# Sixteen expert units ahead of the routing, and token weights read back from memory with repeated rows

## The chip, the cores and the metric

The kernel runs on one core of a Trainium2 chip. Its time is device microseconds (us) of one launch. TensorE multiplies matrices, VectorE and ScalarE work on tiles of on-chip memory, GpSimd does so too but can't read TensorE's output banks, SyncE issues transfers. Each engine runs its own instructions in program order and waits on semaphores for the others.

## The reference, cut to what matters

`x` has 2048 tokens of 256 features. Three layers follow each other, the mixture-of-experts layer once more at the end in this kernel's order (`attention`, `experts`, `linear attention`, `experts`); each adds its result to `x` after a layer norm of its input. The change is in the experts:

```python
router_probs = softmax(x @ gate_weight.T)              # 32 experts
router_top_value, router_indices = top_k(router_probs, 8)
routing_weights = router_top_value / sum(router_top_value)
...                                                    # secondary experts move to a similar primary one
combine = sum(one_hot(rerouted_indices, 32) * routing_weights[..., None], axis=1)   # tokens x 32
def expert_step(y, params):                            # for each of the 32 experts, 96 features wide
    wgu, wd, cw = params
    g, u = split(x @ wgu.T, 2, axis=-1)
    h = silu(g) * u
    y = y + h @ wd.T * cw[:, None]
```

Only the last line needs the token's weight `cw`. All experts are computed for all tokens.

## The kernel before, in words

The inner features of all experts, 32 x 96 = 3072, are laid out as 24 tiles `j` of 128 (`JT`), the tokens as 4 blocks `b` of 512 (`NB`). A **unit** is one tile for one block, so an experts stage has 96 units, `n` = 4j + b, and the kernel has two such stages (`moe_stage`). All numbers go as a high and a low part (`fp32r`), and each product takes three matmuls.

For each unit TensorE makes the gate and the up product (`gate_and_up`, 12 matmuls of 512 columns, L920), then spreads the tokens' weights over the 128 features of the tile by one matmul with a 0/1 matrix (`weights`, L935), then makes the output of the unit before (`outputs`, 12 matmuls of 256 columns, L946). The chain of a unit runs over the other engines: ScalarE takes silu of the gate (L967), VectorE multiplies by up (L1000) and by the spread weights (L1003), ScalarE rounds to the high part (L980), GpSimd subtracts to get the low part (L895). VectorE also adds the output to the residual (L992). GpSimd splits the next tile's weights in three pieces of two instructions (L826, L828). There is one output bank pair (`out_ps`) and two banks each for gate, up and spread weights. The output matmuls of the first turn multiply zeros and add nothing.

Ahead of the units stands the routing: layer norm, logits (L1117, L1106), softmax, top 8 and their indices (L1221, L1224), one-hot (L1228), turned one-hot (L1128), similarity rows (L1135), products and their sums (L1244, L1249 on VectorE for half of the tokens, L1142 on TensorE for the other half), a row of small VectorE instructions (L1257 to L1268), the weighted one-hot (L1271) and its sums (L1150, L1279), three bf16 parts of them (L1284, L1287), turned (L1155). Two units (`EARLY = 2`) have their gate, up and silu made between L1142 and L1150. The order is the written program order of each engine. Between the linear-attention stage and the second experts stage `clear_stage` sets semaphores back on GpSimd while all engines wait.

Of the kernel before, what the change touches and what calls it, by code (L numbers as in the profile page):

```python
# [48 lines left out]
class Shared:  # L49


    def __init__(self, nc, ctx):
        self.made = {}
# [7 lines left out]
    def sem(self, name):  # L61

        if name not in self.made:
            self.made[name] = self.new_sem(name)
        return self.made[name]


def clear_stage(nc, S, prefixes):

    block_ctx = ExitStack()  # L70
    with block_ctx:
        block = block_ctx.enter_context(nc.Block())

        @block.gpsimd
        def _(pool):
            for name, sem in S.made.items():
                if name.split("_")[0] in prefixes:
                    pool.sem_clear(sem)


# [711 lines left out]
class Experts:  # L792


    PIECES = 3

    def __init__(self, nc, S, ctx, name, places, w_in, sel_in):
        sb = lambda n, shape, dt: ctx.enter_context(nc.sbuf_tensor(f"{places}_{n}", shape, dt))
        sem = lambda n: S.sem(f"{name}_{n}")
        NWJ = 2 * KC * P + DM  # L800
        self.DOWN = slice(2 * KC * P, NWJ)
        self.raw = raw = [sb(f"raw{i}", [P, NWJ], FP32) for i in range(2)]
        self.Wh = Wh = [sb(f"w_hi{i}", [P, NWJ], F32R) for i in range(2)]
        self.Wl = Wl = [sb(f"w_lo{i}", [P, NWJ], F32R) for i in range(2)]
        self.zeros = zeros = sb("zeros", [P, KC * P], FP32)
        self.sel = sel = [sb(f"select{i}", [NC * NE, P], BF16) for i in range(2)]
        self.Hh = Hh = [sb(f"inner_hi{i}", [P, TB], F32R) for i in range(2)]
        self.Hl = Hl = [sb(f"inner_lo{i}", [P, TB], F32R) for i in range(2)]
        self.raw_loaded = raw_loaded = [sem(f"raw_loaded{i}") for i in range(2)]
        self.sel_loaded = sel_loaded = [sem(f"select_loaded{i}") for i in range(2)]  # L810
        self.piece_hi, self.w_split, self.inner_lo = piece_hi, w_split, inner_lo = sem("piece_hi"), sem("w_split"), sem("inner_lo")
        PIECES = self.PIECES

        def load(sp, j, i):
            sp.dma_start(raw[i][:, :], w_in[bass.ds(j, 1), :, :].rearrange("j p n -> (j p) n")).then_inc(raw_loaded[i], 16)

        def load_sel(sp, j, i):
            sp.dma_start(sel[i][:, :], sel_in[bass.ds(j, 1), :, :].rearrange("j p n -> (j p) n")).then_inc(sel_loaded[i], 16)

        def split(pool, piece, l, i):  # L820

            cols = slice(piece * KC * P, (piece + 1) * KC * P)
            count = l * (2 * PIECES) + (PIECES * i + piece + 1)
            if piece == 0:
                pool.wait_ge(raw_loaded[i], l * 16 + 16)
            pool.tensor_tensor(Wh[i][:, cols], raw[i][:, cols], zeros[:, :], ALU.add).then_inc(piece_hi, 1)  # L826
            pool.wait_ge(piece_hi, count)
            pool.tensor_tensor(Wl[i][:, cols], raw[i][:, cols], fp(Wh[i][:, cols]), ALU.subtract).then_inc(w_split, 1)  # L828

        def prefetch(sp):  # L830
            for i in range(2):
                load(sp, i, i)
                load_sel(sp, i, i)

        def prepare(pool):

            pool.memset(zeros[:, :], 0.0)
            for z in (Hh[1], Hl[1], Wh[1], Wl[1]):
                ins = pool.memset(fp(z[:, :]), 0.0)
            ins.then_inc(inner_lo, 1)  # L840
# [10 lines left out]

# [926 lines left out]
```

## Time and profile before

| | us |
|---|---|
| median of 3 runs | 3196.9 (3196.64 to 3213.08) |
| the profiled execution | 3199.39 |
| its span, first to last instruction | 3197.6 |
| busy: TensorE, VectorE, ScalarE, GpSimd | 2900.6, 2169.8, 1607.2, 1278.5 |
| first experts stage | from about 1901 to 2408 |
| second experts stage | from about 2686 to the end |

The mean granted clock of TensorE is 0.967 of its full speed. A stage's times in the trace are counted from the first instruction. Where an instruction ends a wait, the row names it behind an arrow. A busy time of TensorE is that of pipelined matmuls: rows that start 0.23 us apart can each be shown with 0.39 us.

### The profile page before, as it was taken

What the parts mean: (1) busy time and instruction counts of PE and PEld (TensorE: products, weight loads), DVE (VectorE), ACT (ScalarE), POOL (GpSimd) and SP (SyncE); (2) the same over time, 40 slices, a digit from 0 to 9 for tenths busy, and PEclk for the clock granted to TensorE, in tenths of its full rate; (3) what the DMA queues carried; (4) which work ended last, traced back from release to release, by engine and by line L of the source; (5) the groups of instructions that cost most, each with busy time, mean ns of one, the idle gap of its engine ahead of it and who ended that gap; (6) DMA issues with size and microseconds to landing.
All of it is one profiled execution on the core that took longest, in us unless ns stands there. A gap on an engine that the chain in (4) does not pass through costs nothing. (4 is left out here: it accounts for less than half of the span.)

```text
span 3197.6 us, 41942 instructions
## 1 busy us (share of the span) xinstructions
PE 2900.6 (91%) x14914; PEld 1905.1 (60%) x14914; DVE 2169.8 (68%) x2792; ACT 1607.2 (50%) x2185; POOL 1278.5 (40%) x928
## 2 busy tenths in 40 slices
PE   5999999999999999999999976999997664799999
PEld 3555555555555555555555545888886653688887
DVE  7676666677666667666776657555556997755555
ACT  3667666767766776667677641222222202122222
POOL 5333443333343334333334321555552470255554
PEclk9999999999999999999999988999998777899999
DMA  2898888898888988888988850000001001000001
GB/s 71 159 165 162 152 161 160 145 170 163 147 161 159 162 155 160 162 147 158 168 155 156 160 103 4 23 26 21 26 11 45 14 27 33 6 27 21 26 21 37
DMA packets 1096749, 321.96 MB, mean 101 GB/s; under 512 B 1073424, under 2 KB 1085200, under 8 KB 1096208
## 3 DMA queue, kind: packets, MB, share of 16 engines
q1 hardware_dynamic: 1096592, 319.86, 53.1%
q8 instruction: 99, 1.62, 0.2%
q14 instruction: 58, 0.48, 0.1%
HBM read 47.16 MB, written 4.19 MB: 16 GB/s over the span
## 5 line engine op out<-in xcount | busy, mean ns | idle before, releaser
L389 POOL TENSOR_TENSOR a_exponentials_lo<-a_exponentials,a_exponentials_hi 128x1024 f16<-128x1024 f32 x128 | 272.9, 2132 | 1141.5 <-ACT a_exponentials_hi L610 1141.5
L610 ACT ACTIVATE a_exponentials_hi<-a_exponentials 128x2048 f16<-128x2048 f32 x256 | 488.7, 1909 | 9.1
L895 POOL TENSOR_TENSOR me_inner_lo<-mr_e_inner,me_inner_hi 128x512 fp32r<-128x512 f32 x192 | 248.3, 1293 | 530.0 <-ACT me_inner_hi L980 530.0
L679 DVE TENSOR_REDUCE a_halfmax<-a_scores_front 128x1 f32<-128x1024 f32 x256 | 312.7, 1221 | 204.8 <-PE a_scores_front L454 204.4
L462 PE MATMUL a_out<-a_turned_hi,a_values_hi 128*128 128x512 f16 x1056 | 402.6, 381 | 1.0 <-DVE residual L729 1.0
L462 PE MATMUL a_out<-a_turned_hi,a_values_lo 128*128 128x512 f16 x1056 | 401.1, 380 | 0.0
L679 DVE TENSOR_REDUCE a_halfmax<-a_scores_back 128x1 f32<-128x1024 f32 x256 | 313.4, 1224 | 102.3 <-PE a_scores_back L454 93.3
L600 ACT ACTIVATE a_exponentials<-a_scores_front,a_negmax 128x1024 f32<-128x1024 f32 x256 | 284.1, 1110 | 169.3 <-DVE a_negmax L684 169.3
L980 ACT ACTIVATE me_inner_hi<-mr_e_inner 128x512 fp32r<-128x512 f32 x192 | 121.6, 633 | 438.0 <-DVE mr_e_inner L1003 438.0
L697 DVE TENSOR_TENSOR a_exponentials_lo<-a_exponentials,a_exponentials_hi 128x2048 f16<-128x2048 f32 x129 | 295.0, 2287 | 0.9 <-ACT a_exponentials_hi L610 0.9
L600 ACT ACTIVATE a_exponentials<-a_scores_back,a_negmax 128x1024 f32<-128x1024 f32 x256 | 283.7, 1108 | 0.0
L390 POOL TENSOR_TENSOR a_exponentials_lo<-a_exponentials,a_exponentials_hi 128x1024 f16<-128x1024 f32 x128 | 273.2, 2135 | 0.0
L992 DVE TENSOR_TENSOR residual<-residual,mr_comb_ps 128x1024 f32<-128x1024 f32 x194 | 236.8, 1221 | 47.1 <-PE mr_comb_ps L946 47.1
L946 PE MATMUL mr_comb_ps<-me_w_hi,me_inner_hi 128*128 128x256 f32 x776 | 257.6, 332 | 5.9 <-POOL me_inner_lo L895 3.8
L454 PE MATMUL a_scores_back<-a_keys_hi,a_queries_hi 128*128 128x512 f16 x512 | 195.5, 382 | 60.8 <-ACT a_exponentials L600 60.8
L462 PE MATMUL a_out<-a_turned_lo,a_values_hi 128*128 128x512 f16 x1056 | 238.7, 379 | 0.0
L920 PE MATMUL mr_sim_rows<-normed_hi,me_w_hi 128*128 128x512 f32 x576 | 226.7, 394 | 0.9 <-DVE mr_candidates L1252 0.9
L920 PE MATMUL mr_sim_rows<-normed_lo,me_w_hi 128*128 128x512 f32 x576 | 226.4, 393 | 0.0
L920 PE MATMUL mr_sim_rows<-normed_hi,me_w_lo 128*128 128x512 f32 x576 | 224.0, 389 | 0.0
L967 ACT ACTIVATE mr_e_silu<-mr_sim_rows 128x512 f32<-128x512 f32 x192 | 114.8, 598 | 216.4 <-PE mr_sim_rows L920 216.4
L946 PE MATMUL mr_comb_ps<-me_w_hi,me_inner_lo 128*128 128x256 f32 x776 | 221.6, 286 | 0.0
L946 PE MATMUL mr_comb_ps<-me_w_lo,me_inner_hi 128*128 128x256 f32 x776 | 221.1, 285 | 0.0
(293 smaller groups left out, 6552.7 us busy)
## 6 DMA issues: line engine op xcount, KB each, us to landing
me_raw<-in_experts_w SPq DMA_DIRECT2D x48, 384.0 KB, 3.1
a_codes<-in_wqkv_codes SPq DMA_DIRECT2D x18, 385.5 KB, 4.5
a_scales<-in_wqkv_scales SPq DMA_DIRECT2D x18, 384.0 KB, 4.4
a_turned_hi<-a_exponentials_hi SPq DMA_TRANSPOSE x256, 4.8
a_turned_lo<-a_exponentials_lo SPq DMA_TRANSPOSE x256, 4.5
a_out_codes<-in_wo_codes SPq DMA_DIRECT2D x17, 128.0 KB, 3.0
a_out_scales<-in_wo_scales SPq DMA_DIRECT2D x17, 128.0 KB, 3.4
residual<-in_x SPq DMA_DIRECT2D x4, 512.0 KB, 5.3
```

What stands on the lines that cost most here:

```text
L389: pool.tensor_tensor(El[t][:, 0:HALF], E[t][:, 0:HALF], Eh[t][:, 0:HALF], ALU.subtract)
L390: pool.tensor_tensor(El[t][:, HALF:], E[t][:, HALF:], Eh[t][:, HALF:], ALU.subtract).then_inc(e_lo_pool, 1)
L454: mm = pe.matmul(bank[:, c * TB:(c + 1) * TB], q[qq][:, t * P:(t + 1) * P], k[hh][:, cols], start=(q is Qh and k is Kh), stop=(q is Ql))
L462: mm = pe.matmul(obank[:, :], (Vh if v == "h" else Vl)[hv][:, kt, :], (Th if e == "hi" else Tl)[qv][:, kt, :], start=(i == 0), stop=(i == ...
L600: act.activation(E[t % 2][:, keys], half_of(t, half), ACT.Exp, bias=negmax[:, t:t + 1], scale=SCALE, accum_out=rowsum[qq][:, t, half:half ...
L610: act.activation(Eh[t % 2][:, :], E[t % 2][:, :], ACT.Copy).then_inc(e_hi, 1)
L679: dve.tensor_reduce(halfmax[:, t, half:half + 1], half_of(t, half), AX.X, ALU.max).then_inc(half_ready, 1)
L697: dve.tensor_tensor(El[i][:, :], E[i][:, :], Eh[i][:, :], ALU.subtract).then_inc(e_lo_dve, 1)
L895: pool.tensor_tensor(Hl[q][:, :], h[q][:, :], fp(Hh[q][:, :]), ALU.subtract).then_inc(inner_lo, 1)
L920: mm = pe.matmul(bank[q], w[i][:, cols], x[:, c, block_of(b)], start=(c == 0 and k == 0), stop=(c == KC - 1 and k == 2))
L946: mm = pe.matmul(out_ps[:, t, :], g[q][:, cols], w[i][:, DOWN], start=(k == 0), stop=(k == 2))
L992: dve.tensor_tensor(x, x, out_ps[:, :, :], ALU.add).then_inc(out_added, 1)
```

## The change: what it does

- **Early units.** Sixteen units (tiles 0 to 3) have gate and up made during the routing, in between its TensorE work (`early`). Their silu and a copy of up are kept in SBUF for all sixteen (`X.silu`, `X.up`); GpSimd multiplies the two (L1022 of the new kernel). Gate and up of units 0 and 1 of the remaining 80 are also made there (`first_inner`).
- **Double units.** After the routing, 16 steps each make the output of one early unit and one ordinary unit in one accumulation (`double_outputs`, 24 matmuls), and 64 ordinary steps follow. Two output bank pairs are used in turn.
- **Token weights.** They are no longer cut in bf16 parts and spread by a matmul. The fp32 sums are turned, written to memory (`combine`, 32 rows of 2048) and read back by SyncE with each expert's row repeated over the features of a tile (`load_weights`). VectorE's second multiply then has both inputs in SBUF.
- **Routing.** Both halves of the similarity sums are VectorE's; TensorE's sums of L1142 are gone.
- **Semaphores.** The clearing is done by GpSimd at the start of the linear-attention stage and of the first experts stage; the block of its own is gone. GpSimd's clearing of inner and weight buffers (L839) is gone.

The diff, cut to its core:

```diff
@@ hybrid_block
         for i in range(2):
-            if i == 1:
-                clear_stage(nc, S, ("mn", "mr", "me"))
...
+            combine = nc.dram_tensor(f"weights_by_expert{i}", (NE, TOK), FP32).ap()
+            moe_stage(nc, S, "mr", f"mr{i}", a["gate_w"], a["similarity"], a["notdiag"], a["iota"], a["experts_w"],
+                      combine, out if i else None, () if i else ("a", "n1"))
@@ linear_stage
         def _(pool):
+            S.clear(pool, ("mn", "mr", "me"))
@@ Experts
+    EJ = 4
+    EU = EJ * NB
+    SPL = 2 * NB
@@ SyncE
+            def load_weights(j, where, cols=slice(0, TOK), landed=None):
+                first = (j * P) // FF
+                cut = (first + 1) * FF - j * P
+                for e, f0, f1 in ((first, 0, cut), (first + 1, cut, P)):
+                    sp.dma_start(room[f0:f1, where, cols], combine[e:e + 1, cols].broadcast_to(
+                        [f1 - f0, cols.stop - cols.start])).then_inc(landed or X.cw_loaded[where], 16)
...
+            for h in range(2):
+                cols = slice(h * HALF * P, (h + 1) * HALF * P)
+                sp.wait_ge(comb_stored, 2 * (h + 1))
+                sp.dma_start(combine[:, cols], by_row[0:NE, cols]).then_inc(X.comb_saved[h], 16)
+            for h in range(2):
+                cols = slice(h * HALF * P, (h + 1) * HALF * P)
+                sp.wait_ge(X.comb_saved[h], 16)
+                for j, where in ((0, early_place(0)), (EJ, place(EJ))):
+                    load_weights(j, where, cols, X.cw_first if h == 0 else None)
+            load_weights(1, early_place(1))
+            load_weights(EJ + 1, place(EJ + 1))
@@ GpSimd
-            for z in (Hh[1], Hl[1], Wh[1], Wl[1]):
-                ins = pool.memset(fp(z[:, :]), 0.0)
+            split_early(0)
+            split_early(1)
+            for u in range(EU):
+                pool.wait_ge(X.early_stored, u + 1)
+                pool.tensor_tensor(X.silu[:, u, :], X.silu[:, u, :], X.up[:, u, :], ALU.mult).then_inc(X.early_step, 1)
+                if u % NB == NB - 1 and u // NB + 2 <= EJ:
+                    split_early(u // NB + 2)
+            for m in range(EU):
+                early_low(m)
+                low(m, m % 2)
...
@@ TensorE
-                pe.matmul(comb_ps[q], sel[i][:, :], combine[:, block_of(b)], start=True, stop=True).then_inc(comb_made, 1)
-            for e in range(NE):
-                mm = pe.matmul(cand_ps, S.ident[:, :], by_sec[0].rearrange("p s t k e -> p (s t k) e")[:, :, e],
-                               start=(e == 0), stop=(e == NE - 1))
+            for u in range(0, 4):
+                early(u)
+            pe.wait_ge(sim_ready, 1)
+            turn_hot(0)
+            early(4)
+            similar_rows(0)
+            turn_hot(1)
+            early(5)
+            early(6)
+            similar_rows(1)
+            for u in range(7, EU):
+                early(u)
+            first_inner(0)
             pe.wait_ge(weighted_ready, 1)
             for k in range(TOPK):
                 mm = pe.matmul(comb0_ps, S.ident[:, :], weighted[0][:, :, k, :], start=(k == 0), stop=(k == TOPK - 1))
             mm.then_inc(comb0_made, 1)
+            turn_weights(0)
+            first_inner(1)
+            turn_weights(1)
+            pe.wait_ge(comb_stored, 4)
+            for m in range(EU):
+                double_outputs(m)
+                n = m + 2
+                j = EJ + n // NB
+                inner(n, n % 2, j % 2, n % NB, PIECES * j)
@@ VectorE
+            dve.wait_ge(comb0_made, 1)
+            dve.tensor_copy(comb[:, tiles(0), :].rearrange("p t e -> p (t e)"), comb0_ps).then_inc(comb_ready, 1)
+            dve.tensor_reduce(comb[:, tiles(1), :], weighted[1].rearrange("p t k e -> p t e k"), AX.X, ALU.add).then_inc(comb_ready, 1)
...
+                silu_up(m, m % 2)
+                if m == 0:
+                    dve.wait_ge(X.cw_first, 64)
...
+                dve.wait_ge(X.early_step, m + 1)
+                dve.tensor_tensor(X.silu[:, m, :], X.silu[:, m, :], room[:, where, block_of(b)], ALU.mult).then_inc(X.early_ready, 1)
+                dve.wait_ge(X.up_used, m + 1)
+                dve.tensor_tensor(X.h[m % 2][:, :], X.h[m % 2][:, :], room[:, place(EJ + j), block_of(b)],
+                                  ALU.mult).then_inc(X.inner_ready, 1)
```

How the instructions stand now. On TensorE, in the routing of the first experts stage, these rows follow the last logits before (`mr_hot_ps` and `mr_sim_rows` are output banks, L920 is the gate product of the first unit):

```order
1118 L1106 MATMUL mr_logits<-identity_sb,mr_logits_by_expert 128x32 x8
1119 L1128 MATMUL mr_hot_ps<-mr_identity_bf,mr_onehot 128x128 x8
1120 L1128 MATMUL mr_comb_ps<-mr_identity_bf,mr_onehot 128x128 x8
1121 L1135 MATMUL mr_sim_rows<-mr_similarity_parts,mr_onehot_turned 128x128 x48
1122 L1142 MATMUL mr_logits<-mr_product,identity_sb 128x128 x32
1123 L920 MATMUL mr_sim_rows<-normed_hi,me_w_hi 128x512
```

and these now (`mr_banks` are the eight output banks, L1060 is gate and up of the early units, 48 rows stand between the first and the turned one-hot at 1167):

```order
1118 L1053 MATMUL mr_banks<-identity_sb,mr_weights_by_feature 128x32 x8
1119 L1060 MATMUL mr_banks<-normed_hi,mr_e_w_hi 128x512
1166 L1060 MATMUL mr_banks<-normed_hi,mr_e_w_lo 128x512
1167 L1141 MATMUL mr_banks<-mr_identity_bf,mr_weights_by_feature 128x128 x8
1168 L1060 MATMUL mr_banks<-normed_hi,mr_e_w_hi 128x512
1180 L1152 MATMUL mr_banks<-mr_similarity_parts,mr_weights_by_expert 128x128 x24
1181 L1141 MATMUL mr_banks<-mr_identity_bf,mr_weights_by_feature 128x128 x8
```

Four units of gate and up now stand ahead of the turned one-hot, one between its first half and the first similarity rows, and the 32 sums of L1142 are gone.

On GpSimd, from the clearing of zeros to the first unit's low part, the rows before are:

```order
118 L837 MEMSET me_zeros 128x256
119 L839 MEMSET me_inner_hi 128x512
120 L839 MEMSET me_inner_lo 128x512
121 L839 MEMSET me_w_hi 128x768
122 L839 MEMSET me_w_lo 128x768
123 L826 TENSOR_TENSOR me_w_hi<-me_raw,me_zeros 128x256
124 L828 TENSOR_TENSOR me_w_lo<-me_raw,me_w_hi 128x256
```

and now, behind twelve split instructions of tiles 0 and 1 (L1022 is the multiply of an early silu by up, L984 and L986 the split, L995 and L999 the two low parts of a double unit):

```order
132 L1022 TENSOR_TENSOR mr_e_early_silu<-mr_e_early_silu,mr_e_early_up 128x512 x4
133 L984 TENSOR_TENSOR mr_e_w_hi<-mr_e_raw,mr_e_zeros 128x256
134 L986 TENSOR_TENSOR mr_e_w_lo<-mr_e_raw,mr_e_w_hi 128x256
153 L1022 TENSOR_TENSOR mr_e_early_silu<-mr_e_early_silu,mr_e_early_up 128x512 x4
154 L995 TENSOR_TENSOR mr_e_early_inner_lo<-mr_e_early_silu,mr_e_early_inner_hi 128x512
155 L999 TENSOR_TENSOR mr_e_inner_lo<-mr_e_inner,mr_e_inner_hi 128x512
156 L984 TENSOR_TENSOR mr_e_w_hi<-mr_e_raw,mr_e_zeros 128x256
157 L986 TENSOR_TENSOR mr_e_w_lo<-mr_e_raw,mr_e_w_hi 128x256
```

Sixteen multiplies of two SBUF tiles and 24 more split instructions now stand on GpSimd in the time of the routing, in which it had nothing before, and a double unit has two low parts.

On VectorE the second multiply reads an output bank before (`mr_hot_ps`, here the spread weights):

```order
402 L1000 TENSOR_TENSOR mr_e_silu_up<-mr_e_silu,mr_sim_rows 128x512
403 L1003 TENSOR_TENSOR mr_e_inner<-mr_e_silu_up,mr_hot_ps 128x512
404 L992 TENSOR_TENSOR residual<-residual,mr_comb_ps 128x1024
```

and now the weights read back into SBUF (`mr_weights_by_feature`), twice in a double unit:

```order
391 L1380 TENSOR_TENSOR mr_e_inner<-mr_e_silu,mr_banks 128x512
392 L1401 TENSOR_TENSOR mr_e_early_silu<-mr_e_early_silu,mr_weights_by_feature 128x512
393 L1403 TENSOR_TENSOR mr_e_inner<-mr_e_inner,mr_weights_by_feature 128x512
```

The two multiplies by weights have both inputs in SBUF.

## Rows read from the trace of the kernel before

**Rows 1.** Second experts stage, two stretches: length; PE, PEld, DVE, ACT, POOL; PEclk; DMA.
```profile
2682.00:2765.00 83.00, 44.50 (x250) 38.01 (x250) 64.56 (x177) 19.69 (x31) 7.93 (x13) 0.78 0.06 19
2765.00:3197.00 432.00, 423.87 (x2396) 356.89 (x2396) 250.23 (x289) 118.04 (x191) 223.06 (x234) 0.99 0.08 25
```

**Rows 2.** Chain that ended last, in order of time: start, us, what.
```profile
2732.55 14.33 PE mr_logits L1142 x64
...
2767.67 2.58 PE mr_comb_ps L946 x12
...
2780.70 1.44 PE mr_comb_ps L946 x12
2782.13 2.75 PE mr_sim_rows L920 x12
2785.11 1.44 PE mr_comb_ps L946 x12
...
3190.07 2.94 PE mr_comb_ps L946 x12
```

**Rows 3.** Timeline of one unit, VectorE, ScalarE, GpSimd: start, us, instruction, idle before.
```profile
2022.34 0.69 DVE L1003 TENSOR_TENSOR mr_e_inner<-mr_e_silu_up,mr_sim_rows 128x512 f32<-128x512 f32 x1
2023.06 0.63 ACT L980 ACTIVATE me_inner_hi<-mr_e_inner 128x512 fp32r<-128x512 f32 x1 [2.27 <-DVE mr_e_inner L1003]
2023.22 1.22 DVE L992 TENSOR_TENSOR residual<-residual,mr_comb_ps 128x1024 f32<-128x1024 f32 x1 [0.19 <-PE mr_comb_ps L946]
2023.77 1.30 POOL L895 TENSOR_TENSOR me_inner_lo<-mr_e_inner,me_inner_hi 128x512 fp32r<-128x512 f32 x1 [1.61 <-ACT me_inner_hi L980]
2025.02 0.74 POOL L826 TENSOR_TENSOR me_w_hi<-me_raw,me_zeros 128x256 fp32r<-128x256 f32 x1
2025.84 0.74 POOL L828 TENSOR_TENSOR me_w_lo<-me_raw,me_w_hi 128x256 fp32r<-128x256 f32 x1
```

**Rows 4.** Timeline of TensorE in the second routing.
```profile
2711.71 0.44 PE L1106 MATMUL mr_logits<-identity_sb,mr_logits_by_expert 32*128 32x32 f32 x4 [0.32 <-ACT mr_logits_by_expert L1166]
2723.05 1.01 PE L1128 MATMUL mr_hot_ps<-mr_identity_bf,mr_onehot 128*128 128x128 bf16 x8 [10.91 <-DVE mr_onehot L1228]
...
2725.99 4.43 PE L1135 MATMUL mr_sim_rows<-mr_similarity_parts,mr_onehot_turned 128*128 128x128 bf16 x48
...
2754.88 3.72 PE L1150 MATMUL mr_sim_rows<-mr_product,identity_sb 128*128 128x256 f32 x16 [1.81 <-DVE mr_product L1271]
```

**Rows 5.** Timeline of VectorE in the second routing.
```profile
2720.61 4.49 DVE L1228 TENSOR_TENSOR mr_onehot<-mr_indexf,mr_iota 128x2048 bf16<-128x2048 f32 x2
...
2727.62 9.66 DVE L1244 TENSOR_TENSOR mr_product<-mr_sim_rows,mr_onehot 128x512 f32<-128x512 f32 x16 [1.50 <-PE mr_sim_rows L1135]
2737.31 4.42 DVE L1249 TENSOR_REDUCE mr_candidates<-mr_product 128x128 f32<-128x4096 f32 x1
...
2747.30 0.42 DVE L1257 TENSOR_REDUCE mr_best<-mr_candidates 128x64 f32<-128x256 f32 x1
...
2752.53 4.49 DVE L1271 TENSOR_TENSOR mr_product<-mr_onehot,mr_coef 128x2048 f32<-128x2048 bf16 x2
2757.06 3.62 DVE L1279 TENSOR_REDUCE mr_comb<-mr_product 128x256 f32<-128x2048 f32 x1
```

**Rows 6.** DMA issues of the whole run: KB each, median us to landing.
```profile
me_raw<-in_experts_w SPq DMA_DIRECT2D x48, 384.0 KB, 3.1
...
l_tables<-in_cos SPq DMA_DIRECT2D x1, 1024.0 KB, 6.6
```

**Rows 7.** Timeline of GpSimd at the start of the linear-attention stage.
```profile
2415.59 3.95 POOL L1407 TENSOR_TENSOR l_w_lo<-l_w,l_w_hi 128x1792 fp32r<-128x1792 f32 x1
```

**Rows 8.** Timeline of VectorE at the same place, and at the second layer norm.
```profile
2415.77 3.79 DVE L143 TENSOR_TENSOR n_rsd_square<-n_rsd 128x8 f32<-128x8 f32 x1
2419.60 0.17 DVE L144 TENSOR_TENSOR n_rsd_square<-n_rsd_square,n_var_eps 128x8 f32<-128x8 f32 x1
...
2685.84 2.71 DVE L130 BATCH_NORM_STATS2 mr_n_stats<-residual 128x6 f32<-128x256 f32 x8 [4.04 <-PEq L71]
```

More of the change, by code:

```diff
@@ L1055, in moe_stage @@
[L1055 to L1061 removed]
+        by_row = sb("weights_by_expert", [P, TOK], FP32)
@@ L1062, in moe_stage @@
+        turned_ps = [banks[0:NE, 6:8, :].rearrange("p k n -> p (k n)"), banks[0:NE, 4:6, :].rearrange("p k n -> p (k n)")]
+        norm = Norm(nc, S, ctx, "mn", f"{places}_n", product.rearrange("p (t d) -> p t d", d=DM),
+                    [banks[:, b, :] for b in range(NB)])
         gate_loaded, loaded = sem("gate_loaded"), sem("loaded")
@@ L1096, in _, with round_ @@
             pool.tensor_tensor(gl[:, :, :], gate[:, :, :], fp(gh[:, :, :]), ALU.subtract).then_inc(gate_ready, 1)
-            experts.prepare(pool)
-            work.gpsimd(pool)
+            pool.memset(X.zeros[:, :], 0.0).then_inc(X.zeros_ready, 1)
+            pool.wait_ge(X.zeros_ready, 1)
+            split_early(0)
[8 more added lines that the diff above has]
+                low(m, m % 2)
+                j, b = EJ + m // NB + 1, m % NB
+                if m == PIECES - 1:
+                    split(b, j % 2, PIECES * j + b)
+                else:
+                    split_next(m, b, j % 2, j // 2 + 1, PIECES * j)
+            def round_(l, last):
+                for i in range(SPL):
+                    n = l * SPL + (EU + i)
+                    low(n, i % 2)
+                    b, t = i % NB, i // NB
+                    if not (last and t == 1):
+                        split_next(n, b, 1 - t, l + (EJ + 1 + t), l * (2 * PIECES) + PIECES * (2 * EJ + 1 + t))
+            with pool.Fori(0, LOOPS - 1) as l:
+                round_(l, False)
+            round_(LOOPS - 1, True)
         @block.tensor
@@ L1107, in turn_logits, with gate_or_up, early @@
                 return mm
+            def gate_or_up(half, bank, i, b):
+                for c in range(KC):
+                    cols = slice((half * KC + c) * P, (half * KC + c + 1) * P)
+                    for k, (w, x) in enumerate(((X.Wh, S.xh), (X.Wh, S.xl), (X.Wl, S.xh))):
+                        mm = pe.matmul(bank, w[i][:, cols], x[:, c, block_of(b)],
+                                       start=(c == 0 and k == 0), stop=(c == KC - 1 and k == 2))
+                return mm
+            def early(u):
+                j, b = u // NB, u % NB
+                if b == 0:
+                    pe.wait_ge(X.w_split, PIECES * j + 2)
+                if u >= 2:
+                    pe.wait_ge(X.early_silu, u - 1)
+                gate_or_up(0, gate_ps[u % 2], j % 2, b).then_inc(X.early_gate, 1)
+                if u >= 2:
+                    pe.wait_ge(X.early_stored, u - 1)
+                gate_or_up(1, up_ps[u % 2], j % 2, b).then_inc(X.early_up, 1)
@@ new lines, in _, with round_ @@
+            first_inner(1)
[4 more added lines that the diff above has]
+                n = m + 2
+                j = EJ + n // NB
+                inner(n, n % 2, j % 2, n % NB, PIECES * j)
+            def round_(l, last):
+                for i in range(SPL):
+                    n = l * SPL + (EU + i)
+                    unit_outputs(n, i % 2, i // NB, i % NB, l * (2 * PIECES) + PIECES * (2 * EJ + i // NB))
+                    k = i + 2
+                    if not (last and k >= SPL):
+                        inner(n + 2, i % 2, (k // NB) % 2, k % NB, l * (2 * PIECES) + PIECES * (2 * EJ + k // NB))
```

558 lines of the change are left out of this document (283 added, 275 removed).

## The prediction, made before the run

> **What bounds the kernel now.** I read three views in this order. The busy time by stretches shows two kinds of time in an experts stage [rows 1]: 432 us of units in which TensorE is busy 424, at a granted clock of 0.99, and 83 us of norm and routing in which it is busy 44.5 at 0.78. Only removed TensorE work shortens the first; the second can take TensorE work in its holes. The chain that ended last says the same [rows 2]: one output group of 12 matmuls (1.44 us) and one gate and up (2.75) after the other, and in the routing one long TensorE piece, the 14.33 us of L1142. From 2780.70 to 2785.11 a unit takes 4.41: 1.44 + 2.75 and 0.22 to 0.23 for the spread of the weights (L935). The timeline of a unit shows how far the other engines are behind TensorE [rows 3]: from VectorE's weighting at 2022.34 to the end of GpSimd's low part at 2025.07 it is 2.73 us, and with the multiply by up ahead of it about 3.5 from the last up product. The next output group starts 4.2 us after that product. So 0.7 us are spare, in every unit. The first experts stage has the same program; I take it as equal.
>
> **1. The spreading matmul goes.** 192 times 0.22 = 42 us of TensorE, all on the path [rows 2]. A unit has then 2.75 + 1.44 = 4.19, a double one 5.63. What is late next: the chain of 3.5 against 4.19 leaves 0.6. TensorE stays the bound if the weighting, which now reads the weights from SBUF, isn't held up.
>
> **2. VectorE against GpSimd.** The row to go by is in the linear stage: a product of two SBUF tiles of 8 columns, 0.17 us when alone, took 3.79 when issued 0.18 after a GpSimd subtraction of 3.95, and ended with it [rows 7, 8]. The add of residual and output bank, on the other hand, takes its 1.22 across the start of GpSimd's low part [rows 3]. So an instruction with one input in a bank passes, one with two SBUF inputs waits for the GpSimd instruction in flight. The weighting is now of the second sort. In an ordinary unit GpSimd runs from 1.43 after the weighting's start to 4.24 (2026.58 - 2022.34) [rows 3], and the next weighting comes 4.19 after it: 0.05 late, three times in a row, then a unit without a split. Worst 0.15, under the 0.6 spare: price nothing. In a double unit GpSimd has two low parts and a split, 1.43 + 2 x 1.29 + 1.56 = 5.57 against 5.63: nothing, with nothing to spare there. If the cover were gone, a unit would wait for a whole split instruction, 0.74.
>
> The Trainium skill's page "SBUF — State Buffer", section "SBUF: two separate sides", calls this an exclusive lock: a VectorE instruction with two SBUF inputs and a GpSimd one that reads SBUF exclude each other for the whole instruction. By that rule the change moves work from the safe to the locked sort in 160 of 160 steps; without the rule the sum above is the same less 0.15 us of one unit. The trace agrees (3.79 against 0.17).
>
> **3. Gate and up of 18 units in the routing.** The second stage's logits are turned at 2712.15 [rows 4]. From there TensorE has 16 early units and one first inner one, 17 x 2.75 = 46.8; the two turnings of the one-hot 2 x 1.0 and the similarity rows 4.4 [rows 4], together 53.2, so it comes to the sums of L1150 at 2765.3. It was idle or on L1142 there before, with 5.5 us of two units. These follow directly on the logits' matmuls, so I take the 2.75 of full clock; the price of half clock is with the rivals.
>
> Is VectorE ready by 2765.3? One-hot of the first half at 2722.9; rows back at about 2729; eight products 4.83 and a sum 4.42 to 2738.7 (similarity rows of the second half come at 2737.8, hidden); again 4.83 + 4.42 to 2748.0; the small row from L1257 to L1271, 2752.53 - 2747.30 = 5.2, to 2753.3; weighting of the first half 2.25, 2755.6 [rows 5]. That is 9.7 early. Removing L1142 costs VectorE one sum of 4.42 and its waits. Now GpSimd is beside it with 16 multiplies of 1.29 and 18 split instructions of 0.74 in this window. About 18 VectorE instructions of two SBUF inputs (one-hot, small row, weighted) can each meet one. Low end 0, high end 18 x 1.29 = 23 us; nearest row, one wait per split instruction of 0.74 in the small row and 1.3 at the large ones, some 9 to 10. I take 9.5: just hidden by the 9.7. At the high end it would show 13 per stage.
>
> GpSimd's own lateness only matters for tiles 2 to 4, whose splits have 5 to 8 us before TensorE asks; nothing.
>
> **4. The way of the weights.** They go through memory now. From 2765.3: sums of the first half 3.7 [rows 4], copy 0.4 and sum 3.6 on VectorE [rows 5], turning 1.0, two ScalarE stores 1.2: 2775.5. First inner unit 1 lies beside it. SyncE issues the second save, then four reads one behind the other, 2.2 us by my estimate, 2777.7. They bring 1 MB. Landing: between 3.1 us for 384 KB and 6.6 for 1024 KB [rows 6]; rows of repeated source are not shown in the trace; I take 4.5: 2782.2. Then one early weighting 0.7, high part 0.63, two low parts 2 x 1.29, 0.3 of gaps: the first double output starts at S = 2786.5, which leaves TensorE idle for ten to eleven microseconds after about 2775.5. What queues behind this wait on VectorE is only the next units; on SyncE the further reads, needed 2 and 4 units later.
>
> **5. After S.** 94 output groups of 1.44 and 78 gate and up of 2.75 end with the last up product at S + 349.9; chain 3.5, last group 2.94 as before [rows 2]; 1.4 for a first double group at the lower clock (before, the first group after the wait took 2.58 instead of 1.44): S + 357.8 = 3144.3. Before: 3190.07 + 2.94 = 3193.0. Gain 48.7 per stage, 97.4 for two.
>
> **6. The block of clearing.** VectorE's first statistics of the second stage waited 4.04 for the other engines [rows 8]. With the block gone a stage still starts with a short meeting of the engines, for which I leave 0.3: gain 3.7 (between 0 and 4). GpSimd's clearing ahead of the first experts stage delays gate weights that are wanted 15 us later; nothing, at worst 4. Layer norm: the clearing of buffers on GpSimd goes, twelve split instructions come, each up to 0.4 against small VectorE instructions; between -2 and +4 per stage, I take 0.
>
> **Sum.** 97.4 + 3.7 = 101. The profiled execution's 3199.4 gives 3098.3; the median of the runs shown is 2.5 lower, the forecast for a median is 3096.
>
> **The rivals.**
> - *VectorE sets the end of the routing.* If its waits come to 15 to 23 instead of 9.5, or the layer norm costs its 4, S is 6 to 17 later in each stage: 3108 to 3130. For it: GpSimd is busy nine tenths of the time while it splits. Against: it waits for early units in between.
> - *The unit doesn't reach 4.19.* Double units have 0.06 between GpSimd's 5.57 and 5.63. If each step waited 0.2, 160 steps give 32: about 3128. Against: the waits sit in the 0.6 spare.
> - *It is slower: the repeated rows come too slowly.* Each tile needs 1 MB in four units, 16.8 us. It decides from 19 us per MB upward (the 101 us of gain are 0.6 per step, 2.5 per tile on top of 16.8). At 26 us for 1 MB, 40 tiles have 9.2 more: 368 - 101 gives about 3465, at 20 us about 3225. For it: no row of before reads one row to many partitions. Against: 1 MB in 6.6 [rows 6] leaves a factor of 2.5.
> - *The clock.* If TensorE ran the 17 early units at 1.2 GHz, half of full speed, they would take 47 more per stage and eat the gain: about 3190, the same as before. Against: the clock in the units is 0.99 [rows 1], and only in holes lower.
> - *More gain.* TensorE's hole before S is shorter (landing 3.1) and the norm gains: 3082 to 3092.
>
> **How the numbers follow.** Forecast 0.5, VectorE late 0.24, unit not reached 0.08, slow rows 0.04, clock 0.03, more gain 0.11. What a measurement can tell from no change is 0.5%, 16 us: faster ends at 3181. Faster 0.93, same 0.03, slower 0.04. The predicted time is 3096; the range goes from 3076 to 3132.
>
> **What would show it.** In the profile after: L1142's sums and L935 gone, ordinary units 8.4 us per two, double ones 5.6. TensorE busy with few holes from the logits to 2765, then one hole of about 10 us before the first group of 24, which VectorE's wait for the DMA ends. The small VectorE instructions of the routing show 0.7 to 1.3 instead of 0.3. GpSimd busy about 40 us in the routing. Wrong would be: TensorE waiting for GpSimd's low parts in every unit, a PEclk of 0.5 in the early units, or VectorE waiting for the weights of later tiles.

## The result, and the profile after

| | us |
|---|---|
| the changed kernel, median of 4 runs | 3418.39 (3417.66 to 3421.11) |
| the kernel before, beside it, 4 runs | 3198.09 (3196.64 to 3213.08) |
| ratio, 95% interval | 1.0679 [1.0647, 1.0712] |
| span of the profiled execution, mean granted clock | 3416.3, 0.959 |

It is 6.8% slower; forecast was 3% faster. The first things to read of the page are its busy times and the shares of the chain that ended last:

```profile
PE 2902.0 (85%) x14570; PEld 1895.8 (55%) x14570; DVE 2170.4 (64%) x2706; ACT 1605.3 (47%) x2221; POOL 1390.4 (41%) x952
issue 7%; PE 5%; POOL 5%; DVE 1%; ACT 0%; DMA 0%; POOLq 0%; SPq 0%; ACTq 0%; DVEq 0%
```

TensorE is busy as long as before (2902.0 against 2900.6), and no other engine has much more to do than before: GpSimd 112 us more. What has grown by 217 us is the part of TensorE's span in which it stands idle. The busy time by stretches of the second experts stage says where (length; PE, PEld, DVE, ACT, POOL; PEclk; DMA): from the first early unit to the first output group, then the sixteen double steps, then ordinary steps. The column to read first is the one behind the length, TensorE's busy time; the number behind POOL is the granted clock.

```profile
2823.00:2895.00 72.00, 58.66 (x312) 47.98 (x312) 58.79 (x103) 28.16 (x45) 43.86 (x36) 0.93 0.20 56
2895.00:3058.00 163.00, 117.26 (x585) 104.37 (x586) 66.06 (x63) 25.66 (x47) 69.07 (x57) 0.83 0.24 59
3058.00:3400.00 342.00, 269.32 (x1457) 218.94 (x1456) 159.94 (x181) 67.78 (x122) 159.80 (x149) 1.00 0.22 58
```

In [rows 1] TensorE filled 424 of 432 us of units. Here it fills 117 of 163 and 269 of 342, in the part that I had taken as safe; the routing, which I had feared for, is near the forecast (72.2 us from the first early unit to the first output group, 2823.00 to 2895.20, where the prediction had 74.4 from the logits). The chain of waits of the same stage (start, us, what):

```profile
2823.00 11.11 PE mr_banks L1060 x48
...
2895.20 4.36 PE mr_banks L1097 x24
...
2966.42 4.57 PE mr_banks L1097 x24
2976.81 4.51 PE mr_banks L1097 x24
...
3409.97 1.71 PE mr_banks L1097 x12
```

From 2966.42 to 2976.81 a double step (one gate and up; L1097 x24 is the two output groups in one) takes 10.4 us (10.2 on average over the eight from 2895.20), where the forecast had 5.63. The waits (engine, what waits, for whom: us in total, times, longest) name two that matter:

```profile
ACT mr_e_silu L1224 <- PE mr_banks L1060: 837.1, 156, 8.7
...
PE mr_banks L1097 <- POOL mr_e_inner_lo L999: 199.4, 134, 13.0
```

TensorE waits for GpSimd's low part 134 times in 160 steps, which the prediction had listed as the sign that it was wrong. GpSimd isn't slow: it starts late. The timeline of one ordinary step shows why. The output group that starts it is that of unit n; unit n+1's weighting (L1386) is done at 3142.20, and its high part (L1229) has to follow (a number in brackets is how long the engine stood idle before the row, and what ended that):

```profile
3141.41 0.79 DVE L1386 TENSOR_TENSOR mr_e_inner<-mr_e_inner,mr_weights_by_feature 128x512 f32<-128x512 f32 x1
...
3141.71 0.39 PE L1097 MATMUL mr_banks<-mr_e_w_hi,mr_e_inner_hi 128*128 128x256 f32 x1 [1.20 <-POOL mr_e_inner_lo L999]
...
3144.84 0.60 ACT L1224 ACTIVATE mr_e_silu<-mr_banks 128x512 f32<-128x512 f32 x1 [4.53 <-PE mr_banks L1060]
...
3145.33 0.62 ACT L1229 ACTIVATE mr_e_inner_hi<-mr_e_inner 128x512 fp32r<-128x512 f32 x1
...
3146.03 1.26 POOL L999 TENSOR_TENSOR mr_e_inner_lo<-mr_e_inner,mr_e_inner_hi 128x512 fp32r<-128x512 f32 x1 [4.37 <-ACT mr_e_inner_hi L1229]
...
3147.43 0.38 PE L1097 MATMUL mr_banks<-mr_e_w_hi,mr_e_inner_hi 128*128 128x256 f32 x1 [1.27 <-POOL mr_e_inner_lo L999]
```

ScalarE stands idle for 4.53 us and starts L1229 three microseconds after its input was there. What it waits for is not L1229's input but the gate of unit n+2 (L1224), which stands ahead of L1229 in its program. ScalarE's program in the double steps of the changed kernel (L1257 and L1229 the two high parts, L1224 the silu of the unit after next):

```order
318 L1257 ACTIVATE mr_e_early_inner_hi<-mr_e_early_silu 128x512
319 L1229 ACTIVATE mr_e_inner_hi<-mr_e_inner 128x512
320 L1224 ACTIVATE mr_e_silu<-mr_banks 128x512
321 L1257 ACTIVATE mr_e_early_inner_hi<-mr_e_early_silu 128x512
322 L1229 ACTIVATE mr_e_inner_hi<-mr_e_inner 128x512
```

The kernel before has silu n and then high n, in turn (L967 is the silu, L980 the high part):

```order
281 L967 ACTIVATE mr_e_silu<-mr_sim_rows 128x512
282 L980 ACTIVATE me_inner_hi<-mr_e_inner 128x512
283 L967 ACTIVATE mr_e_silu<-mr_sim_rows 128x512
```

So the changed order is high n, silu n+2, high n+1. Silu n+2 can't start before TensorE has made gate n+2, and that product stands behind output group n in TensorE's program. High n+1, its low part and with them output group n+1 then all follow gate n+2, and only the up product of n+2 (1.37) is left to cover them. The step adds up from the rows: 3.13 from the output group to silu, 0.49 to the high part, 0.70 to the low part, 1.40 to the next output group, 5.72 against 4.19. Over all ordinary steps of the stage but the last the mean is 5.65 (62 steps from 3056.93 to 3407.41). In a double step there are two high and two low parts in that chain:

```profile
2965.13 1.74 DVE L1403 TENSOR_TENSOR mr_e_inner<-mr_e_inner,mr_weights_by_feature 128x512 f32<-128x512 f32 x1
...
2972.42 0.60 ACT L1224 ACTIVATE mr_e_silu<-mr_banks 128x512 f32<-128x512 f32 x1 [8.59 <-PE mr_banks L1060]
...
2972.91 0.62 ACT L1257 ACTIVATE mr_e_early_inner_hi<-mr_e_early_silu 128x512 fp32r<-128x512 f32 x1
...
2973.43 0.62 ACT L1229 ACTIVATE mr_e_inner_hi<-mr_e_inner 128x512 fp32r<-128x512 f32 x1
2973.61 1.27 POOL L995 TENSOR_TENSOR mr_e_early_inner_lo<-mr_e_early_silu,mr_e_early_inner_hi 128x512 fp32r<-128x512 f32 x1 [7.29 <-ACT mr_e_early_inner_hi L1257]
...
2974.84 1.71 POOL L999 TENSOR_TENSOR mr_e_inner_lo<-mr_e_inner,mr_e_inner_hi 128x512 fp32r<-128x512 f32 x1
2975.35 1.75 DVE L1403 TENSOR_TENSOR mr_e_inner<-mr_e_inner,mr_weights_by_feature 128x512 f32<-128x512 f32 x1
...
2976.81 0.55 PE L1097 MATMUL mr_banks<-mr_e_early_down_hi,mr_e_early_inner_hi 128*128 128x256 f32 x1 [3.07 <-POOL mr_e_inner_lo L999]
```

Both inputs of the high parts were there at 2966.9 (the end of the first row, the last one made); both wait until 2972.9. The pieces are 6.00 from the output group at 2966.42 to silu, 0.49, 0.70 to the first low part, 1.23 to the second, 1.97 to the next output group: 10.39. TensorE stands idle for 3.07 us, and the 24 matmuls behind that hole take 4.5 us instead of the 2.87 they take without one (e1, below). The granted clock is 0.83 over the double steps.

### The profile page after: what moved, and what is told of

It is laid out like the page before. It is cut to its first block and busy times, and to the rows that moved or that the text cites. A ratio compares the mean times of both kernels' runs of the same rounds, so it can differ in the third digit from the quotient of the medians.

```text
span 3416.3 us, 40862 instructions
## 1 busy us (share of the span) xinstructions
PE 2902.0 (85%) x14570; PEld 1895.8 (55%) x14570; DVE 2170.4 (64%) x2706; ACT 1605.3 (47%) x2221; POOL 1390.4 (41%) x952
## 5 line engine op out<-in xcount | busy, mean ns | idle before, releaser
L1224 ACT ACTIVATE mr_e_silu<-mr_banks 128x512 f32<-128x512 f32 x156 | 93.3, 598 | 837.1 <-PE mr_banks L1060 837.1
L1380 DVE TENSOR_TENSOR mr_e_inner<-mr_e_silu,mr_banks 128x512 f32<-128x512 f32 x160 | 110.0, 687 | 558.7 <-PE mr_banks L1060 558.7
L999 POOL TENSOR_TENSOR mr_e_inner_lo<-mr_e_inner,mr_e_inner_hi 128x512 fp32r<-128x512 f32 x160 | 217.0, 1356 | 384.2 <-ACT mr_e_inner_hi L1229 384.2
L1097 PE MATMUL mr_banks<-mr_e_w_hi,mr_e_inner_hi 128*128 128x256 f32 x640 | 202.1, 316 | 154.4 <-POOL mr_e_inner_lo L999 149.4
L1060 PE MATMUL mr_banks<-normed_hi,mr_e_w_hi 128*128 128x512 f32 x768 | 301.8, 393 | 0.0
L1060 PE MATMUL mr_banks<-normed_lo,mr_e_w_hi 128*128 128x512 f32 x768 | 300.7, 392 | 0.0
L1060 PE MATMUL mr_banks<-normed_hi,mr_e_w_lo 128*128 128x512 f32 x768 | 298.8, 389 | 0.0
L1097 PEld LDWEIGHTS mr_banks<-mr_e_w_hi,mr_e_inner_hi 128*128 128x128 f32 x640 | 131.8, 206 | 207.7 <-POOL mr_e_inner_lo L999 154.0
L453 PE MATMUL a_scores_front<-a_keys_hi,a_queries_hi 128*128 128x512 f16 x512 | 194.8, 380 | 1.7 <-issue 1.7
L1375 DVE TENSOR_TENSOR residual<-residual,mr_banks 128x1024 f32<-128x1024 f32 x160 | 193.2, 1207 | 2.9 <-PE mr_banks L1097 2.7
```

Source lines behind the costliest of these rows:

```text
L453: mm = pe.matmul(bank[:, c * TB:(c + 1) * TB], q[qq][:, t * P:(t + 1) * P], k[hh][:, cols], start=(q is Qh and k is Kh), stop=(q is Ql))
L999: pool.tensor_tensor(X.Hl[q][:, :], X.h[q][:, :], fp(X.Hh[q][:, :]), ALU.subtract).then_inc(X.inner_lo, 1)
L1060: mm = pe.matmul(bank, w[i][:, cols], x[:, c, block_of(b)], start=(c == 0 and k == 0), stop=(c == KC - 1 and k == 2))
L1097: mm = pe.matmul(out_ps[q][:, t, :], g[:, cols], w, start=(k == 0), stop=(k == len(products) - 1))
L1375: dve.tensor_tensor(x, x, out_ps[q], ALU.add).then_inc(X.out_added, 1)
```

## The experiments

Theory A: ScalarE's order costs all of it. Rival B: the lock between VectorE and GpSimd, two SBUF inputs of the weighting, costs all or a good part; the low part in the double step does take 1.71 instead of 1.27, the weighting beside it 1.75. Rival C: the double steps themselves have too much for GpSimd, two low parts and a split in each. The kernel before, beside the first four, ran 3198.31 (median of 7), beside the last four 3200.35 (of 8).

**e1, silu n directly ahead of high n.** Nothing else is changed.

```
             for m in range(EU):
+                if m >= 2:
+                    silu(m, m % 2)
                 act.wait_ge(X.early_ready, m + 1)
...
-                silu(m + 2, m % 2)
...
+                    silu(n, i % 2)
                     high(n, i % 2)
-                    if not (last and i + 2 >= SPL):
-                        silu(n + 2, i % 2)
...
```

> The changed kernel with one thing altered: ScalarE takes the silu of unit n directly ahead of the high part of unit n, where the changed kernel takes the silu of unit n+2 ahead of the high part of unit n+1. Theory A (ScalarE's program order): in the changed kernel the high part of the next unit stands behind a silu whose gate product TensorE makes only after the output group, so gate, silu, high part and low part run one behind the other and TensorE waits 1.2 us in an ordinary step and 3.0 in a double one, and then runs part of the output group at the lower clock. With the order altered the high part runs under the output group and the gate product, an ordinary step is 4.19 to 4.25 us, a double one 5.6 to 5.9, the time 3090 to 3125 us. Theory B (VectorE and GpSimd exclude each other in SBUF): the order of ScalarE does not matter, the lengthened instructions stay, and the time stays above 3350.

Measured: 3099.94 (3097.96 to 3102.47), ratio to before 0.9691 [0.9675, 0.9707]. 318 us are gone with two moved lines. Not all of them were idle time: TensorE is busy 2821.2 us in this kernel and 2902.0 in the changed one, for the same 14570 matmuls, since groups behind a hole took longer there. Its two stretches of steps, in the columns of above:

```profile
2734.00:2823.00 89.00, 88.32 (x562) 81.01 (x563) 45.66 (x60) 27.59 (x46) 56.34 (x56) 0.98 0.43 109
2823.00:3090.00 267.00, 264.85 (x1522) 233.81 (x1522) 159.71 (x191) 77.60 (x126) 147.25 (x154) 1.00 0.29 78
```

Its waits on ScalarE:

```profile
ACT mr_e_inner_hi L1229 <- DVE mr_e_inner L1385: 291.5, 128, 2.4
...
ACT mr_e_silu L1224 <- PE mr_banks L1060: 141.8, 156, 5.0
```

And its chain of waits in the second stage:

```profile
2662.80 11.10 PE mr_banks L1060 x48
...
2713.20 3.47 PE mr_banks L1178 x16
...
2724.53 5.60 DMA mr_weights_by_feature<-weights_by_expert
...
2734.68 4.50 PE mr_banks L1097 x24
...
2753.17 2.87 PE mr_banks L1097 x24
...
2758.79 2.87 PE mr_banks L1097 x24
...
2826.23 1.43 PE mr_banks L1097 x12
...
3088.97 2.59 PE mr_banks L1097 x12
```

TensorE is busy 353 of 356 us. A double step takes 5.62, an ordinary one 4.18 (the 262.7 us from the first one's group at 2826.23 to 3088.97 are 62 of them and a last, shorter one). The double steps have the same two low parts and splits as before the edit, so rival C is out. The wait for the gate has gone from 837.1 to 141.8, and the high part now waits for its own input. The accounting closes in the second stage: from the first output group to the last it is 354.3 us here (2734.68 to 3088.97) and 514.8 in the changed kernel (2895.20 to 3409.97). The difference of 160.5, twice, is 321, and the spans differ by 320.1.

**e2, the kernel before with the changed kernel's ScalarE order.**

```
-                    if m >= early:
-                        silu(act, n, q)
                     act.wait_ge(inner_ready, n + 1)
                     act.activation(Hh[q][:, :], h[q][:, :], ACT.Copy).then_inc(inner_hi, 1)
+                    if not (last and m + 2 >= SPL):
+                        silu(act, n + 2, q)
...
```

> The kernel before with one thing altered: ScalarE's order of the changed kernel, silu of unit n+2 ahead of the high part of unit n+1. No instruction is added and VectorE's weighting still reads an output bank. Theory A: each of some 190 units becomes gate end + silu 0.6 + high 0.6 + low 1.3 against 1.4 of up product and 0.2 of spreading, a wait of 1.0 to 1.2 us on TensorE, and some tenths more at the lower clock: 5.5 to 5.8 us for a unit instead of 4.41, in all 3400 to 3460 us. Theory B: no change, 3197.

Measured: 3428.5 (3426.73 to 3431.15), 1.0716 [1.0698, 1.0734]. Nothing of the change is in this kernel but the order: no early units beyond the two of before, no lock in the weighting, no reading back. Its timeline has the same silu, high part and low part one behind the other:

```profile
3003.35 0.60 ACT L967 ACTIVATE mr_e_silu<-mr_sim_rows 128x512 f32<-128x512 f32 x1 [4.52 <-PE mr_sim_rows L920]
3003.84 0.62 ACT L978 ACTIVATE me_inner_hi<-mr_e_inner 128x512 fp32r<-128x512 f32 x1
3004.54 1.26 POOL L895 TENSOR_TENSOR me_inner_lo<-mr_e_inner,me_inner_hi 128x512 fp32r<-128x512 f32 x1 [2.86 <-ACT me_inner_hi L978]
3005.86 0.39 PE L946 MATMUL mr_comb_ps<-me_w_hi,me_inner_hi 128*128 128x256 f32 x1 [0.96 <-POOL me_inner_lo L895]
...
3011.50 0.39 PE L946 MATMUL mr_comb_ps<-me_w_hi,me_inner_hi 128*128 128x256 f32 x1 [0.96 <-POOL me_inner_lo L895]
```

A unit takes 5.64 instead of 4.41. The order alone costs the kernel before 230 us, which shows A without early units, double steps or two SBUF inputs. It says nothing of C, as the steps here are all ordinary; e1 does.

**e3, one input in a bank.** The changed kernel, whose weightings multiply by the up product again, in its bank, instead of by the weights in SBUF. The outputs of this kernel leave out the token weights; it is for its time alone. The lines cut below are an ordinary step's; the double step's two multiplies are changed in the same way, and the up bank comes free one or two multiplies later than in the changed kernel.

```
...
-                dve.tensor_tensor(X.h[q][:, :], X.h[q][:, :], room[:, where, block_of(b)], ALU.mult).then_inc(X.inner_ready, 1)
+                dve.tensor_tensor(X.h[q][:, :], X.h[q][:, :], up_ps[q], ALU.mult).then_inc(X.inner_ready, 1)
...
```

> The changed kernel, ScalarE's order unchanged; the two multiplies by the token weights take the up product from the output bank as second input instead of the weights in SBUF (the output group is then without the token weights, and the up bank comes free three multiplies later). VectorE then has no instruction of two SBUF inputs in the steps. Theory A: only the low part that meets a multiply gets shorter, 1.7 to 1.3 in a double step: 3395 to 3420 us. Theory B: the waits of TensorE go, 3150 or less.

Measured: 3396.14 (3393.92 to 3398.58), 1.0615 [1.0598, 1.0633]: 22 us better than the changed kernel, a fourteenth of the 318 that e1 gave back. In the timeline the second low part of a double step is back at 1.26:

```profile
2967.86 1.26 POOL L1000 TENSOR_TENSOR mr_e_inner_lo<-mr_e_inner,mr_e_inner_hi 128x512 fp32r<-128x512 f32 x1
```

**e4, both.** e3's edit on e1, so again without the token weights.

> Both alterations together: silu directly ahead of its own high part, and the multiplies by token weights read the output bank (output without the token weights). Beside the first of these kernels it shows what the exclusion in SBUF costs once the order is right. Theory A with my sum of the spare time: nothing in ordinary steps, 0 to 0.3 us in a double one, so 0 to 10 us less than the kernel with the order alone. If the double step has nothing to spare, 10 to 30 less.

Measured: 3097.12 (3096.58 to 3098.23), 0.968 [0.9664, 0.9697], against e1's 0.9691 [0.9675, 0.9707]: the intervals overlap. The medians differ by 2.8 us, the outermost runs by 5.9. The same lock costs 22 us in the wrong order and, as far as can be told, some 3 or nothing in the right one, where TensorE is busy in 353 of 356 us of steps. B is a small term of A's loss, not a cause of its own.

**e5, the right order in the ordinary steps only.** The double steps stay as in the changed kernel.

```
-                    high(n, i % 2)
-                    if not (last and i + 2 >= SPL):
-                        silu(n + 2, i % 2)
+                    if i > 1 or not first:
+                        silu(n, i % 2)
+                    high(n, i % 2)
...
```

> The changed kernel with ScalarE's order altered in the 64 ordinary steps only; the 16 double steps of each stage keep the silu of unit n+2 ahead of the high part of unit n+1. Splits the loss by kind of step. If the traces of the two kernels add up, a double step costs 10.2 us against 5.62, 32 of them 146, an ordinary one 5.66 against 4.18, 128 of them 189: so 3100 + 146 = 3240 to 3250 us. If an idle TensorE in one kind of step also slowed the other, the number would lie off this by more than 10.

Measured: 3240.12 (3239.92 to 3241.28), 1.0124 [1.0107, 1.014]. So the 128 ordinary steps cost 178 us, 1.4 each, and the 32 double ones 140, 4.4 each. Over two fifths of the loss sit in a fifth of the steps. The traces of the changed kernel and of e1 give the same split: the sixteen double steps of the second stage take 161.7 us (2895.20 to 3056.93) against 91.6 (2734.68 to 2826.23), the ordinary ones from the first group to the last 353.0 against 262.7, twice the differences being 140 and 181.

**e6, eight early units instead of sixteen** (on e1): `EJ = 2` for `EJ = 4`.

> Silu directly ahead of its own high part everywhere, and 8 early units instead of 16 in each stage (88 steps, 8 of them double). Sizes the term 'gate and up in the routing'. Eight gate and up of 2.75 move behind the routing, 22 us per stage; TensorE comes to the sums of the weighted one-hot 22 us sooner, but VectorE is not done before, so the start of the first output comes at most 4 us sooner (fewer GpSimd multiplies meet VectorE). 18 to 22 per stage: 3136 to 3144 us against 3100. If VectorE had been late because of the early units' multiplies by more than I think, it would be under 3130; if the early units' gain were not real, 3100.

Measured: 3134.4 (3132.51 to 3135.34), 0.9793 [0.9777, 0.9809], a little under the expected 3136 to 3144 and 34.5 above e1. Eight units of 2.75 in each of two stages are 44 us that go back behind the routing. The first output group comes sooner for it, 67.2 us behind the logits instead of 71.9, which is 4.7 and not the at most 4 that I expected: 2 x (22.0 - 4.7) = 34.6, with the first stage taken as equal. So early units do pay once the order is right, and these eight are worth 17 us in a stage, not 22.

**e7, the first inner units later** (on e1): each behind a turning of the weights, on TensorE and, as silu behind store, on ScalarE.

```
-            first_inner(0)
             pe.wait_ge(weighted_ready, 1)
...
             turn_weights(0)
-            first_inner(1)
+            first_inner(0)
             turn_weights(1)
+            first_inner(1)
```

> Silu directly ahead of its own high part, 16 early units, and the first two inner gate and up products behind the turned weights instead of ahead of them (sums, turn, inner 0, turn, inner 1), to fill the hole before the first output. VectorE's weighted one-hot of the first half is ready about when TensorE comes from the last early unit. The start of the first output comes up to 2.7 us sooner per stage, the work behind it is the same: 3094 to 3098 us against 3100. If VectorE is not ready then, 3100.

Measured: 3096.48 (3091.95 to 3098.04), 0.9675 [0.9662, 0.9689]. It lies in the expected 3094 to 3098, but can't be told from e1 (0.9675 to 0.9707). It was meant to start the way of the weights a unit of 2.75 earlier. In its chain VectorE's last product (L1361) stands directly ahead of the sums on TensorE, which it does not in e1: TensorE waits 0.57 us for it. The reads of the weights took 6.84 us there against 5.60 in e1, which eats another 1.2 of what is left.

**e8, 24 early units, eight of them in the hole** (on e1).

```
-    EJ = 4
+    EJ = 6
...
-            for u in range(7, EU):
+            for u in range(7, 16):
                 early(u)
-            first_inner(0)
             pe.wait_ge(weighted_ready, 1)
...
             turn_weights(0)
-            first_inner(1)
+            early(16)
+            early(17)
             turn_weights(1)
+            for u in range(18, EU):
+                early(u)
+            first_inner(0)
+            first_inner(1)
```

The up copies become a ring of six, and the loads of tiles 7 and 8 go behind the first reads of weights on SyncE.

> As the first of this series (silu ahead of its own high part), with 24 early units in each stage, the last eight of them and the two inner products behind the sums of the weighted one-hot, in the hole of some 13 us in which TensorE waits for the weights to go through memory; the up buffers are a ring of six. The hole closes, and with it the lower clock of the first output: 11 to 15 us per stage, 3070 to 3082 us against 3100. If 24 more double-step instructions or later splits cost TensorE waits, or the ring of six holds ScalarE up, 3085 to 3100.

Measured: 3078.29 (3077.72 to 3081.12), 0.9621 [0.9608, 0.9635]. It beats both kernels, and e1 by 21.7 us. Its first output group, in the chain of waits, shows where that comes from:

```profile
2737.70 4.60 PE mr_banks L1101 x24
```

and the same group in TensorE's timeline:

```profile
2737.70 0.36 PE L1101 MATMUL mr_banks<-mr_e_early_down_hi,mr_e_early_inner_hi 128*128 128x256 f32 x1 [2.95 <-POOL mr_e_inner_lo L1003]
```

TensorE works until 2734.75 and waits 2.95 us; in e1 it has nothing from 2722.05 (the end of the last turning) until 2734.68, 12.6 us. The hole is 9.7 us shorter, in two such stages 19 of the 21.7 (the first stage taken as equal). The expectation was only half right: the hole doesn't close, and the first group still takes 4.60. What is left is the chain of silu, high and two low parts behind the last gate.

## Why the prediction was wrong, point by point

**What bounds the kernel, and the 0.7 us spare: the step that failed.** "So 0.7 us are spare, in every unit", and "the chain of 3.5 against 4.19 leaves 0.6" in part 1. Both were read from [rows 3], where the high part waits for VectorE (2.27 behind L1003), that is, in the old order of ScalarE. The prediction priced TensorE, VectorE and GpSimd, and for the wait for the weights it asked what is queued behind it on VectorE and SyncE. ScalarE's queue it left out. The change gives it no more to do (1605.3 us against 1607.2), but its `silu(n + 2, ...)` behind `high(n, ...)` puts a wait for the next but one gate ahead of a ready instruction. With it the chain no longer starts at the unit's own up product but at the next but one gate, and an ordinary step is 5.72 (the rows above) and not 4.19, a double one 10.2 and not 5.63. The term that the prediction had at nothing is 1.4 us in 128 steps and 4.4 in 32 on average (e5, 178 and 140 us), 318 us in all (e1).

**The rest of the sum holds, in part by luck.** With the order put right the kernel does what was forecast of the changed one: 3099.94 against 3096, inside the range. Some of its terms were off and made up for each other.

- Part 1: units of 4.18 and 5.62 where 4.19 and 5.63 stood. L935's 0.22 is off the path [rows 2].
- Part 2: the lock is there (1.71 for 1.27 on GpSimd, 1.75 for 0.69 on VectorE), and it costs some 3 us or nothing in the right order (e4). "Price nothing" was right, as far as e4 can tell for the reason given, that the cover is there; without the cover it is 22 us (e3).
- Part 3: the prediction had TensorE at the sums 53.2 us after the logits were turned, VectorE just ready. In e1 it is 50.4 from the first early unit: the two turnings of the one-hot and the similarity rows, priced at 1.0 and 2.2 each, take 0.46 and 1.36 between busy matmuls. VectorE's last product ends its first half 2 us ahead of TensorE:

```profile
2697.60 0.42 DVE L1347 TENSOR_REDUCE mr_best<-mr_candidates 128x64 f32<-128x256 f32 x1
2698.05 1.25 DVE L1348 TENSOR_TENSOR mr_isbest<-mr_candidates,mr_best 128x256 f32<-128x256 f32 x1
...
2707.70 6.59 DVE L1361 TENSOR_TENSOR mr_weights_by_feature<-mr_weights_by_feature,mr_coef 128x2048 f32<-128x2048 bf16 x2
```

  Two halves of 3.3 us, the first ready at 2711.0, TensorE there at 2713.20. The small row takes 10.1 us where 5.2 stood (2697.60 to 2707.70), with instructions at up to 1.25, and half of the large one 3.3 where 2.25 stood [rows 5]. That is 6 of the 9.5 that were priced for waits, so VectorE was earlier than feared. That the waits are the lock is the prediction's reading; no run takes the splits away.
- Part 4: 16.9 us from the sums to the landing (2713.20 to 2730.13) where 16.9 stood, of which the reads are 5.60 rather than 4.5 and the steps ahead of them shorter. Repeated rows come fast enough: 768 KB in 6.9 us at the median of 30 issues in the changed kernel (first row below), where a plain 1024 KB took 6.6 and a plain 384 KB 3.1 [rows 6]. Beside them 256 KB, the rest of the same tile, take 6.5. S is 71.9 behind the first early unit; it was given as 74.4 behind the logits.
- Part 5: S + 357.8 for the end of the last group. e1: S + 356.9 (3091.56 - 2734.68).
- Part 6: the clearing block. VectorE's first statistics wait 0.32 in place of the 4.04 of [rows 8] (second row, e1). The layer norm, priced at 0, costs 3.5 us in the second stage and 4.0 in the first: from the statistics to the first instruction on the turned logits it is 29.85 us in e1 (2632.99 to 2662.84) and 26.34 before. This and the 3.4 us by which each stage is shorter behind the logits (2.5 before S, 0.9 after) nearly cancel, and that is luck. The norm's extra time lies mostly on TensorE: its last 16 turnings of the norm are one piece of 3.88 us at a granted clock of 0.50, where before they are two pieces of 8 that take 1.41 and 1.16. Why they come so late no run shows.

Of the changed kernel, DMA issues (out<-in, count, KB each, median us):

```profile
mr_weights_by_feature<-weights_by_expert SPq DMA_DIRECT2D x30, 768.0 KB, 6.9
```

Of e1, the second layer norm on VectorE:

```profile
2632.99 2.71 DVE L129 BATCH_NORM_STATS2 mr_n_stats<-residual 128x6 f32<-128x256 f32 x8 [0.32 <-PEq L1443]
```

**The rivals.** "The unit doesn't reach 4.19" named the right place and had the wrong mechanism and size: 0.2 us in each step for GpSimd's load, where 1.4 and 4.4 came from ScalarE's order. "It is slower" was bound to the repeated rows, whose 6.9 us for 768 KB are far from its 19 us per MB. The clock in the early units was not at half: 48 matmuls in 11.11 us are 0.23 each, as before. "VectorE sets the end of the routing" doesn't hold in e1; in e7 it does, by 0.57 us. Since no rival had an in-order engine held up, the range (to 3132) had no room for it, and 0.93 for faster was far too sure: the list of engines was not complete.

## What to carry to other kernels

When a change reorders a loop that is pipelined over several engines, write down each engine's order in the steady step, that of engines with spare time too, and ask of every instruction that waits which ready instruction stands behind it. Spare time read from the old timeline is spare in the old order only. In the trace such a case looks like this: a half-idle engine has a long wait for a product of a later unit, and the instruction behind it started much later than its own input was ready.

## What the runs showed of the hardware

A hole of 3 us on TensorE cost more than itself here. Behind each one (2976.81 and its like) the 24 matmuls of a double group take 4.5 us instead of 2.87: in the timeline of the changed kernel the first 15 of the group at 2966.42 start some 0.21 us apart, the others 0.12. The granted clock over those 15 is 0.50 (row below, in the columns of above), and from 2969.70 to 2973.60 it is 1.00:

```profile
2966.40:2969.60 3.20, 3.18 (x15) 3.20 (x16) 1.60 (x2) 0.00 (x0) 0.00 (x0) 0.50 0.88 187
```

In e8 the first double group shows the same behind 2.95 us (4.60), and e1's last group of 12 is slow too, behind 2.15 us (2.59 instead of 1.43). The ordinary steps of the changed kernel have a hole of 1.2 us each and show a granted clock of 1.00. From the start of the group at 2966.42 to the gate product behind it (2970.83) it is 4.41 us, 1.54 more than 2.87. So of the 4.6 us that such a double step loses some 1.5 are the lower of the two clock levels (1.2 against 2.4 GHz), and the full one comes back within the group.

What the lock takes depends on who is late. VectorE's weighting and GpSimd's low part stretch one another where they meet (1.75 for 0.69, 1.71 for 1.27), but of the 22 us that this cost with ScalarE's late order some 3 at most by the medians were left when TensorE no longer waited for either.
